# Attention scores of four heads in one product on 68 rows, and rotary lengths from the squares of finished queries

### Which function is being tuned?

```python
# tower, 4 layers, 4 heads of 64
a = jax.nn.softmax(jnp.einsum('bhqd,bhkd->bhqk', q, k) * scale, axis=-1)
o = jnp.einsum('bhqk,bhkd->bhqd', a, v)
...
# window attention, 8 heads of 8, with a table of biases
attn = jnp.einsum('bnhd,bmhd->bhnm', q * scale, k)
attn = jax.nn.softmax(attn + bias[None], axis=-1)
out = jnp.einsum('bhnm,bmhd->bnhd', attn, v).reshape(Bw, Nw, Cd)
...
# rotary attention, 16 query heads of 64, one head of keys and values, causal over 17 tokens
def _rmsnorm(x, w):
    return x * jax.lax.rsqrt(jnp.mean(x * x, axis=-1, keepdims=True) + EPS) * w
q = _rmsnorm(_rope(q), q_norm_w)
k = _rmsnorm(_rope(k), k_norm_w)
scores = jnp.einsum('bqgtd,bqgsd->bqgts', q, k) * scale
scores = jnp.where(mask[None, None, None], scores, NEG)
attn = jax.nn.softmax(scores, axis=-1)
out = jnp.einsum('bqgts,bqgsd->bqgtd', attn, v)
```

### What does the change do?

The queries of four heads become the weights of one product on 68 rows, in tower, windows and rotary stage, and the tiles of the softmax have 68 rows in place of 98. In the rotary stage the squares are taken by ScalarE from the finished queries in SBUF (after POOL's sum), for one half a pair of heads at a time, for the other half all at once into E1; TensorE sums the squares of each half directly ahead of that half's scores, and ScalarE turns the sums into reciprocal lengths once VectorE has read the scores. The first projection of each pair has no squares to wait for any more. The diff, cut; constants, the shapes of small tiles and the layout of the mask and the table on the host change to match.

```diff
+        rw_at = used[0]
-        gate = picked[:, 0].rearrange("p a b -> p (a b)")[:, 0:768].rearrange("p (a b c) -> p a b c", a=3, b=32)
+        gate = picked[:, 5].rearrange("p a b -> p (a b)")[:, 0:768].rearrange("p (a b c) -> p a b c", a=3, b=32)
-        E1 = rw.rearrange("p a c -> p (a c)")[:, 0:4096].rearrange("p (q c) -> p q c", q=PIECES)
+        E1 = arena[:, rw_at:rw_at + PIECES * SQUARES].rearrange("p (q c) -> p q c", q=PIECES)
...
         def pe_scores(pe, p, u):
+            o = bank(p, 1 - u)[0:HQ, 0:N].rearrange("p (k i t) -> p k i t", k=HALVES, t=T)
             for i in range(IMG // 2):
-                for two in range(2):
-                    o = bank(p, 1 - u)[64 * two:64 * two + HH, 0:N].rearrange("p (k i t) -> p k i t", k=HALVES, t=T)
-                    last = nc.tensor.matmul(o[:, :, i, :],
-                                            QO[:, p, IMG // 2 * u + i, 2 * two:2 * two + 2, :].rearrange("p h t -> p (h t)"),
-                                            KB[:, p, IMG // 2 * u + i], start=True, stop=True)
+                last = nc.tensor.matmul(o[:, :, i, :], QO[:, p, IMG // 2 * u + i].rearrange("p h t -> p (h t)"),
+                                        KB[:, p, IMG // 2 * u + i], start=True, stop=True)
             last.then_inc(s_psum[p], 1)
         def chance(p, half):
-            return ES[0:ER, p, 512 * half:512 * half + 512].rearrange("p (i t) -> p i t", t=PAD)
+            return ES[0:HQ, p, 512 * half:512 * half + 512].rearrange("p (i t) -> p i t", t=PAD)
         def probs(p, half):
             return chance(p, half)[:, :, 0:T]
         def per_row(stat, p, half):
-            return stat[:, 2 * p + half, :].unsqueeze(2).to_broadcast([ER, IMG, T])
+            return stat[:, 2 * p + half, :].unsqueeze(2).to_broadcast([HQ, IMG, T])
         def nth():
...
-                last = nc.tensor.transpose(bank(p, 1 - half)[:, 128 * s:128 * s + ER],
+                last = nc.tensor.transpose(bank(p, 1 - half)[:, 128 * s:128 * s + HQ],
                                            chance(p, half)[:, 4 * s:4 * s + 4, :].rearrange("p i t -> p (i t)"),
-                                           ident[0:ER, 0:ER])
+                                           ident[0:HQ, 0:HQ])
             last.then_inc(pt_psum[p], 1)
         def act_turned(act, p, a, half):
             act.wait_ge(pt_psum[p], 2 * a + half + 1)
-            nc.scalar.copy(PH[:, 2 * p + half, :].rearrange("p (s k c) -> p s k c", s=SETS, k=2),
-                           bank(p, 1 - half)[:, :].rearrange("p (s k c) -> p s k c", s=SETS, k=2)[:, :, :, 0:HH]).then_inc(
+            nc.scalar.copy(PH[:, 2 * p + half, :].rearrange("p (s c) -> p s c", s=SETS),
+                           bank(p, 1 - half)[:, :].rearrange("p (s c) -> p s c", s=SETS)[:, :, 0:HQ]).then_inc(
                                pt_ready[p], 1)
         def pe_mix(pe, p, a, j):
...
-            return ap.unsqueeze(2).to_broadcast([ER, 2 * IMG, T])
-
-        def squares(p):
-            return ES[:, p, :].rearrange("p (k i r t) -> p k i r t", k=HALVES, i=IMG, r=2)
-
-        def quad_rows(half, two):
-
-            at = 64 * (two ^ half)
-            return slice(at, at + HH)
+            return ap.unsqueeze(2).to_broadcast([HQ, 2 * IMG, T])
+
+        def squares(p, half):
+            return (E1 if half else ES)[:, p, :].rearrange("p (i r t) -> p i r t", i=IMG, r=QUADS)
+
+        def length_sums(p, half):
+            return bank(p, 0)[0:HQ, N + 2 * IMG * half:N + 2 * IMG * half + 2 * IMG]
         def pe_rot_query(pe, p, w):
             for half in range(HALVES):
                 last = nc.tensor.matmul(bank(p, half)[:, 0:N], w[rows(half), :], zv(p)[rows(half)], start=True, stop=True)
             last.then_inc(centered[p], 1)
-        def pe_rot_lengths(pe, p, two):
+        def pe_rot_lengths(pe, p, half):
+            at = length_sums(p, half).rearrange("p (u r i) -> p u r i", u=2, r=2)
             for i in range(IMG):
-                for half in range(HALVES):
-                    at = bank(p, 0)[quad_rows(half, two), N:N + 64].rearrange("p (k u r i) -> p k u r i", k=HALVES, u=2, r=2)
-                    last = nc.tensor.matmul(at[:, half, i // 8, :, i % 8],
-                                            squares(p)[:, half, i, :, :].rearrange("p r t -> p (r t)"), pair_ones,
-                                            start=True, stop=True)
+                last = nc.tensor.matmul(at[:, i // 8, :, i % 8], squares(p, half)[:, i].rearrange("p r t -> p (r t)"),
+                                        pair_ones, start=True, stop=True)
             last.then_inc(var_psum[p], 4)
         def pe_rot_scores(pe, p, half):
             for i in range(IMG):
-                for two in range(2):
-                    o = bank(p, i // 8)[quad_rows(half, two), 0:N].rearrange("p (k i t) -> p k i t", k=HALVES, t=T)
-                    last = nc.tensor.matmul(o[:, :, i % 8, :],
-                                            QQ[:, half, p, i, 2 * two:2 * two + 2, :].rearrange("p h t -> p (h t)"),
-                                            KK[:, half, p, i], start=True, stop=True)
+                o = bank(p, i // 8)[0:HQ, 0:N].rearrange("p (k i t) -> p k i t", k=HALVES, t=T)
+                last = nc.tensor.matmul(o[:, :, i % 8, :], QQ[:, half, p, i].rearrange("p h t -> p (h t)"),
+                                        KK[:, half, p, i], start=True, stop=True)
             last.then_inc(s_psum[p], 1)
         def pe_rot_turn(pe, p, a, half):
             pe.wait_ge(probs_ready[p], 2 * a + half + 1)
             if half:
                 pe.wait_ge(o_ready[p], 4 * a + 2)
+            else:
+                pe.wait_ge(rstd_ready[p], rot_rstd(a - A_ROT) + 12)
             for u in range(2):
                 for s in range(4):
-                    last = nc.tensor.transpose(bank(p, u)[:, 128 * s:128 * s + ER],
+                    last = nc.tensor.transpose(bank(p, u)[:, 128 * s:128 * s + HQ],
                                                rot_chance(p, half)[:, 16 * u + 4 * s:16 * u + 4 * s + 4, :].rearrange(
-                                                   "p i t -> p (i t)"), ident[0:ER, 0:ER])
+                                                   "p i t -> p (i t)"), ident[0:HQ, 0:HQ])
             last.then_inc(pt_psum[p], 1)
         def pe_rot_mix(pe, p, a, half, m):
...
-                    last = nc.tensor.matmul(bank(p, 0)[rows(half), 0:N], roto[:, QUADS * g + (r ^ 2 * half), :], QQ[:, half, p, :, r, :],
+                    last = nc.tensor.matmul(bank(p, 0)[rows(half), 0:N], roto[:, QUADS * g + r, :], QQ[:, half, p, :, r, :],
                                             start=r == 0, stop=r == QUADS - 1)
             last.then_inc(y_psum[p], 1)
+        def rot_rstd(g):
+
+            return 2 * (K_TILE + 1) + 16 * g
+
         def act_rot_squares(act, p, k):
-            act.wait_ge(centered[p], C_TILE + 2 * k + 2)
-            nc.scalar.activation(squares(p)[:, :, :, k % 2, :], both(p), ACT.Square).then_inc(squared[p], 2)
-
-        def act_rot_lengths(act, p, g):
-            done = 2 * (K_TILE + 1) + 16 * g
-            act.wait_ge(var_psum[p], K_TILE + 1 + 8 * g + 8)
-            act.wait_ge(r_turned[p], 2 + 2 * QUADS * (g + 1))
-            for two in range(2):
-                at = slice(64 * two, 64 * two + HH)
-                nc.scalar.activation(qr[at, p].rearrange("p k c -> p (k c)"), bank(p, 0)[at, N:N + 64], ACT.Ln,
-                                     bias=eps_t[at, 1:2], scale=1.0 / DIM).then_inc(rstd_ready[p], 4)
-            for two in range(2):
-                at = slice(64 * two, 64 * two + HH)
-                act.wait_ge(rstd_ready[p], done + 4 * two + 4)
-                nc.scalar.activation(qr[at, p], qr[at, p], ACT.Exp, scale=-0.5).then_inc(rstd_ready[p], 4)
+            act.wait_ge(r_done[p], k + 2)
+            nc.scalar.activation(squares(p, 0)[:, :, k % QUADS, :], QQ[:, 0, p, :, k % QUADS, :], ACT.Square).then_inc(
+                squared[p], 1)
+
+        def act_rot_other_squares(act, p, g):
+            act.wait_ge(r_done[p], QUADS * g + QUADS + 1)
+            if g == 0:
+                act.wait_ge(picked_by["dve"], PICKER.count("dve"))
+                act.wait_ge(g_biased, ROUTED.index((SLOTS, 0)) + 1)
+            nc.scalar.activation(E1[:, p, :], QQ[:, 1, p].rearrange("p i r t -> p (i r t)"), ACT.Square).then_inc(
+                squared[p], 4)
+
+        def act_rot_lengths(act, p, g, half):
+            act.wait_ge(s_biased[p], 2 * (A_ROT + g - A_WIN) + half + 1)
+            at = qr[:, p, half, :]
+            nc.scalar.activation(at, length_sums(p, half), ACT.Ln, bias=eps_t[0:HQ, 1:2],
+                                 scale=1.0 / DIM).then_inc(rstd_ready[p], 4)
+            act.wait_ge(rstd_ready[p], rot_rstd(g) + 8 * half + 4)
+            nc.scalar.activation(at, at, ACT.Exp, scale=-0.5).then_inc(rstd_ready[p], 4)
         def act_rot_exp(act, p, a, half):
```

(55 more changed lines are left out.)

### Where does the old version spend its time?

The page is one execution under the profiler, slowest core; times in us unless marked ns, Lnnn a source line. Parts: engine busy times, 40 slices in busy tenths (PEclk is TensorE's granted clock), DMA queues, the critical chain, the costliest instruction groups (busy, mean ns, idle before and its releaser), DMA issues.

```text
span 662.5 us, 21240 instructions
## 1 busy us (share of the span) xinstructions
PE 585.1 (88%) x9214; PEld 419.9 (63%) x9214; DVE 334.3 (50%) x726; ACT 395.8 (60%) x900; POOL 185.3 (28%) x244
## 2 busy tenths in 40 slices
PE   6999979979988987986699999996988999899996
PEld 5666547737745764763487777665766767665553
DVE  4677544326425524633457745668655487554200
ACT  2789666586567568658837847742543534443664
POOL 9002232112212212224622100247643365420000
PEclk9999999899989989999959999987887988878899
DMA  8999261001000000000000001000000000000000
GB/s 327 422 424 421 78 258 33 2 0 32 3 0 30 0 0 1 3 1 1 1 2 4 2 3 35 2 2 3 3 3 2 3 3 4 3 2 1 1 18 18
DMA packets 7191, 35.67 MB, mean 54 GB/s; under 512 B 3138, under 2 KB 3522, under 8 KB 4802
## 3 DMA queue, kind: packets, MB, share of 16 engines
q1 hardware_dynamic: 7106, 34.42, 13.2%
HBM read 33.86 MB, written 0.56 MB: 52 GB/s over the span
## 4 chain that ended last, share of the span: by engine, by line
PE 63%; ACT 15%; DVE 11%; issue 4%; DMA 3%; POOL 2%; SPq 1%; ACTq 0%; DVEq 0%; POOLq 0%
PE banks L466 8%; PE banks L452 5%; PE banks L546 5%; PE banks L795 4%; PE banks L378 4%; PE banks L345 3%; PE banks L598 3%; DMA arena<-in_img 3%; PE banks L308 3%; PE banks L1084 3%; PE banks L432 2%; PE banks L1002 2%; PE banks L573 2%; PE banks L1071 2%; PE banks L562 2%
## 5 line engine op out<-in xcount | busy, mean ns | idle before, releaser
L426 POOL TENSOR_TENSOR ES<-ES,stats 98x272 f32<-98x272 f32 x48 | 33.2, 692 | 137.2 <-DVE stats L422 137.1
L1171 ACT ACTIVATE arena<-arena 128x3072 f32<-128x3072 f32 x16 | 44.2, 2765 | 19.7 <-DMA arena<-in_img 19.5
L460 ACT COPY arena<-banks 128x272 f32<-128x272 f32 x96 | 32.9, 388 | 36.6 <-PE banks L452 36.2
L1667 POOL TENSOR_TENSOR arena<-arena,NR 128x544 f32<-128x544 f32 x32 | 40.2, 1258 | 51.8 <-DVE NR L1446 51.7
L452 PEld LDWEIGHTS banks<-PH,VT 32*64 32x64 f32 x1536 | 41.7, 135 | 14.6 <-issue 12.2
L546 PE MATMUL banks<-Z,arena 64*128 64x272 f32 x256 | 47.6, 486 | 2.3 <-DVE NR L1446 1.8
L452 PE MATMUL banks<-PH,VT 32*64 32x68 f32 x1536 | 48.5, 228 | 0.9 <-ACT arena L460 0.9
L795 PE MATMUL banks<-arena,VT 128*64 128x256 f32 x384 | 46.6, 393 | 2.0 <-DMA arena<-in_img 1.9
L308 PE MATMUL banks<-SQ,consts 128*128 128x272 f32 (+1 forms) x112 | 37.5, 438 | 11.8 <-ACT SQ L317 8.5
L339 POOL TENSOR_SCALAR Z<-NR,lvec 128x272 f32<-128x272 f32 x32 | 21.2, 666 | 93.9 <-DVE NR L333 74.0
L345 PE MATMUL banks<-Z,AB 128*128 128x272 f32 x128 | 37.0, 410 | 5.6 <-POOL Z L339 4.5
(11 more groups left out here) (208 smaller groups left out, 1283.2 us busy)
## 6 DMA issues: line engine op xcount, KB each, us to landing
arena<-in_img SPq DMA_DIRECT2D x16, 1536.0 KB, 15.3
arena<-in_ff_r SPq DMA_DIRECT2D x1, 2064.0 KB, 11.1
LW<-in_layers SPq DMA_DIRECT2D x4, 483.5 KB, 3.5
arena<-in_rot_w SPq DMA_DIRECT2D x1, 1216.0 KB, 6.3
PH<-in_w_patch SPq DMA_DIRECT2D x1, 768.0 KB, 3.9
arena<-in_win_w SPq DMA_DIRECT2D x1, 704.0 KB, 4.0
out<-arena SPq DMA_DIRECT2D x8, 68.0 KB
arena<-in_top_w SPq DMA_DIRECT2D x1, 512.0 KB, 3.4
```

What stands on the lines that cost most here:

```text
L426: nc.gpsimd.tensor_tensor(probs(p, half), probs(p, half), per_row(rc, p, half), ALU.mult).then_inc(probs_ready[p], 1)
L460: nc.scalar.copy(QO[:, p, j:IMG:4, :, :].rearrange("p s h t -> p s (h t)"), bank(p, j % 2)[:, 0:N].rearrange("p (s c) -> p s c", s=SETS)). ...
L1171: nc.scalar.activation(sqi[tick % SQ_RING], img[tick % RING], ACT.Square).then_inc(img_sq, 1)
L1667: nc.gpsimd.tensor_tensor(q, q, NR[:, p].rearrange("p k (i t) -> p k i t", t=T), ALU.add).then_inc(r_done[p], 1)
```

### What were the times without the change?

| | us |
|---|---|
| median of 3 runs (lowest to highest) | 665.89 (660.51 to 666.7) |
| time of the profiled execution | 664.58 |
| its span | 662.5 |
| TensorE busy | 585.1 (88%) |
| ScalarE busy | 395.8 (60%) |
| VectorE busy | 334.3 (50%) |
| POOL busy | 185.3 (28%) |
| scores of tower and windows, L378, 1536 instructions | 36.1 |
| rotary lengths, L553, 1024 instructions | 20.8 |
| rotary scores, L562, 1024 instructions | 20.1 |
| transposes of probabilities, L432 192 and L573 128 instructions | 25.0 and 17.5 |

### What was predicted before the run?

TensorE was taken to bound the stages changed. 44 us for 68-row products, less 8 for transposes, less 5 for moved squares, plus 3 of new waits gave +34 us: 700 us, range 676 to 722.

### Faster or slower?

Run time went up by 15.0%.

The changed kernel takes 764.69 us (758.51 to 767.49, 4 runs) against 664.57 us before (660.51 to 666.7, 4 runs): 1.150 times as long, 95% interval 1.140 to 1.160, so 100 us slower. The profiled execution took 758.51 us with a span of 756.7 us. TensorE was busy for 683.2 us (90%), 98.1 us longer than before, and idle for 73.5 us in place of 77.4 us: the whole loss is TensorE's busy time. VectorE (330.1 us), ScalarE (394.1 us) and POOL (184.5 us) hardly changed, and in the chain that ended last TensorE went from 63% to 72%.

What follows compares the result with a forecast made beforehand.

Steps and rivals of the forecast that it cites:

- the new order: Rotary stage: squares leaving the way between query and rotation save 5 us; sums before scores and ScalarE's wait add 3 us.
- +52 us of TensorE, 0.85 of it on the path: Scores and lengths: 1792 pairs at 29 ns more each, +52 us of TensorE, about 0.85 on the path, 44 us.
- The price of one product: Scores and lengths: one product on 68 columns takes about 68 ns, 29 ns more than the pair it replaces.
- The sum at full clock: 68-row products: 44 us added on the path, less 8 us given back by the transposes.
- The saving on the transposes: Transposes stream 68 columns in place of 98: at most 34 ns each, 11 us over 320, counted as 8 us.
- Tower and windows: Shares of the +52 us of TensorE outside the rotary stage: 15 us in the tower, 7 us in the windows.
- The way to the other side: A lone 68-column load overlaps the stream before it, costing 37 ns or less: 655 us; faster by over 1%: 0.09.

### Why was the prediction wrong?

The direction was right and the size was not: slower by some 34 us was forecast, 700 us in a range of 676 to 722, and the kernel took 764.69 us, 100 us more than before.

**The main cause of the measured outcome is the clock.** In the rotary stage the granted clock of TensorE fell from 0.85 to 0.62, for long stretches to its lower level of 1.2 GHz (0.50); in such a stretch of 7.4 us TensorE was busy without a gap. What it did before the clock fell were the products of the new order: sums of squares, 32 instructions that each load 68 columns of weights and stream 2, directly followed by scores, 32 instructions that load 68 and stream 34. With the sums alone made to stream 64 columns through the same weights (and ScalarE reading them in another order), the clock was 0.90 and the kernel took 708.49 us in place of 764.69: 56 of the 100 us, given back by more work. The scores that this run leaves alone fell from 55.8 to 34.2 us. The first burst of the stage shows it by itself: behind the same wait of 1.69 us, the scores after sums of 2 columns took 3.73 us, and after sums of 64 columns 2.11 us. ScalarE reads the sums of a burst only after these scores, so its other order has no part in that.

**The step that failed** is the sum "+52 us of TensorE, 0.85 of it on the path": it priced 1792 instructions at 29 ns more than the pair of 34-column ones that each replaces, from rows before the change, and took for granted that the stage keeps the clock it had. The prediction has no term for what the new stream of products does to the clock; it put this at nothing without a reason, and 56 us were measured. A second term was wrong with it: the new order, counted as a saving, cost time (below).

**The price of one product was right.** 68 ns for an instruction with 68 columns of weights was read off the rows of other shapes (39 ns a pair with 34 columns, 64 ns a pair with 64, 132 ns with 128); measured at full clock are 62 ns for the sums and 65 for the scores, against 37 ns, start to start, for the pair it replaces. At the lower level they take 114 and 117 ns. The Trainium skill, page "TensorE: Matmul & The Clock Gate", section "LDWEIGHTS (loading the stationary operand)", puts a load at its number of columns divided by 1.2, in ns, whatever the rows; for 68 columns that is an estimate of 57 ns. This case's trace agrees within 15% at full clock; at half clock the trace has twice as much, and the measurement decides. The page "TensorEngine Tiling (Array Packing)" of the Trainium skill, section "Key Properties", says that different tiles of the array can load and multiply in parallel; the trace agrees, since two loads of 34 columns on two halves of the array take 37 ns a pair and one load of 68 takes over 60.

**The sum at full clock** comes out near the forecast. The kernel with 68 rows and widened sums took 708.49 us, and with pairs everywhere, the same new order and widened sums 675.44 us. So 68 rows cost 33 us where the clock is 0.89 to 0.90; 44 less the 8 of the transposes were forecast. The saving on the transposes came out as counted: 8 us were forecast, 7.7 us measured (25.0 + 17.5 to 20.5 + 7.2 + 7.1 us).

**The new order** was counted as a saving of 5 us less 3 us of new waits. With pairs put back everywhere, so that only the order was left, the kernel took 691.29 us, 28 us more than before (1.042 times, 1.039 to 1.046). Some 16 of these are the clock as well: with its sums streaming 34 columns in place of 2 it took 675.44 us, and the clock of the rotary stage went from 0.74 to 0.89. The 10 us that remain show as waits: TensorE idles 32.8 us of the rotary stage in place of 17.2, of which 11.0 us are a new wait for ScalarE's squares ahead of the sums. The wait that the saving was to come from did vanish (21.1 us of VectorE idle behind ScalarE, 2.3 us of idle time after the change), but TensorE's own wait for VectorE's rotations is some 14 us before and in this last run alike (12.2 us of it before stood ahead of the sums of squares). That those 21.1 us would shorten the path was not borne out.

**Tower and windows** were given 22 us of TensorE; it was 22.7 us (36.1 to 58.8). In the profile the rotary scores start 11 us later for it and for all else that lies ahead. Whether that is the price stays open. In the profiles of the five kernels with 68 rows there, which run the same instructions up to that point, the first rotary sum of squares starts anywhere from 444.9 to 458.4 us; in the two with pairs there and the same new order it starts at 441.0 and 448.4 us.

**The way to the other side**, that a lone load of 68 columns costs no more than the pair, is refuted by the same 62 to 65 ns against 37.

Put together: about 10 us are waits of the new order, 33 us the 68-row products where the clock is kept, 56 us the clock. The split is that of these runs: with pairs in the rotary stage, the same instructions had a clock of 0.82 there in one profiled kernel and 0.74 in another, so the clock's share is no fixed price. 68 rows in the old order were not run, so how much of the 56 us the merged products would have cost without the new order is open. What in the chip sets the clock was not tried beyond this; shown is that streaming more columns through the same weights brings it back.

### What carries over to other kernels?

Before products are merged, price them by columns of weights: here two loads of 34 columns on separate halves of the array took 37 ns, and one load of 68 columns took 62 to 65 ns. Then ask what the merged or regrouped products do to TensorE's clock, since every other product of the stage pays for it; here a burst that loads many weights and streams almost nothing brought it down, though TensorE was busy for 235.6 of 250 us. A cheap test is to let the same weights stream more columns: here the kernel got 56 us faster with more work, and the granted clock rose with it.

### What did the runs show of the hardware that had not been expected?

A busy TensorE is not enough to hold the upper level: in the burst at 640.2 to 647.6 us it was busy for 7.40 of 7.40 us at a granted clock of 0.50. One instruction of the sums at full clock takes 62 ns with 2 columns streamed and 63 ns with 64, so the added columns are free and the clock that they bring back is worth 56 us. The fall is not tied to 68 rows: with the products of the kernel before, the sums merely put together in front of the scores, the rotary stage went from 0.85 to 0.74, and to 0.89 once the sums streamed 34 columns. Nor is the clock fixed by the instructions: with the same instructions in the rotary stage (pairs, in the new order) it was 0.82 in the profile of the kernel with 68 rows in tower and windows, and 0.74 in that of the kernel with pairs there too.
